# The second and third binary layer by one level of Strassen's product, on eight cores

**Profiler page.** How to read it: one execution, slowest core, us unless ns; L and a number is a source line. 1 busy time by engine, 2 the same in 40 slices (tenths; PEclk the granted TensorE clock), 3 DMA queues, 4 the chain that set the end, 5 groups by cost and what they waited for, 6 DMA issues and landing times.

```text
span 1723.8 us, 19272 instructions; the slowest of 8 cores (1706.6 to 1723.8 us)
## 1 busy us (share of the span) xinstructions
PE 1668.9 (97%) x7824; PEld 756.5 (44%) x7824; DVE 481.0 (28%) x636; ACT 355.6 (21%) x381; POOL 100.5 (6%) x86
## 2 busy tenths in 40 slices
PE   3998999999899999999999999999999999999998
PEld 2443444444344444444444444444444444444443
DVE  5129887899760000000000112330000000000010
ACT  2216675667300000000010001330000000000000
POOL 2001111111000000000011110000000000001010
PEclk9999788899999999999999999999999999999999
DMA  8904114111261111111122332240111111123241
GB/s 199 175 24 118 30 38 69 43 31 32 92 196 39 48 37 37 37 37 37 37 86 86 110 98 56 75 128 25 37 43 44 37 37 37 37 61 110 61 145 38
DMA packets 48662, 116.69 MB, mean 68 GB/s; under 512 B 5312, under 2 KB 21824, under 8 KB 48448
## 3 DMA queue, kind: packets, MB, share of 16 engines
q1 hardware_dynamic: 41376, 92.39, 18.0%
q0 software_dynamic: 4896, 14.69, 5.4%
q10 hardware_dynamic: 2304, 8.39, 1.5%
HBM read 113.36 MB, written 16.78 MB: 75 GB/s over the span
## 4 chain that ended last, share of the span: by engine, by line
PE 88%; DVE 6%; issue 3%; ACT 1%; DMA 1%; DVEq 0%; SPq 0%; ACTq 0%
PE ps L433 64%; PE ps L322 11%; PE ps L383 5%; PE ps L390 2%; PE ps L419 2%; DVE mem L688 2%; PE ps L340 2%; PE ps L348 2%; DVE w L648 1%; DVE wo_sb L708 1%; PE ps L311 0%; DVE n L675 0%; DVE bnd L683 0%; DVE stats_sb L604 0%; DMA xt<-x_tm 0%
## 5 line engine op out<-in xcount | busy, mean ns | idle before, releaser
L433 PE MATMUL ps<-h_sb,kr 128*128 128x512 f16 x5120 | 1105.4, 379 | 2.2 <-DVE po L744 2.2
L433 PEld LDWEIGHTS ps<-h_sb,kr 128*128 128x128 fp8e4 x5120 | 500.9, 98 | 606.5 <-issue 2.6
L448 ACT ACTIVATE h_sb<-ps,tcols_sb 128x1024 f16<-128x1024 f32 x128 | 142.5, 1113 | 1043.9 <-PE ps L433 825.1
L760 DVE TENSOR_SCALAR kr<-kr 128x1024 int32<-128x1024 int32 x80 | 61.3, 768 | 894.7 <-DMA kr<-k1t 692.3
L322 PE MATMUL ps<-xn_sb,w 128*128 128x512 f16 x1024 | 234.5, 390 | 8.8 <-ACT h_sb L448 7.1
L322 PEld LDWEIGHTS ps<-xn_sb,w 128*128 128x128 fp8e4 x1024 | 101.9, 100 | 137.5 <-issue 39.0
L383 PE MATMUL ps<-xn_sb,kq_sb 128*128 128x512 f16 x512 | 128.7, 410 | 1.3 <-issue 1.3
L825 POOL TENSOR_TENSOR accb<-accb,xr 128x1024 f32<-128x1024 f32 x16 | 37.6, 2348 | 1205.0 <-DMA xr<-x_fm 1205.0
L383 PEld LDWEIGHTS ps<-xn_sb,kq_sb 128*128 128x128 bf16 x512 | 52.6, 104 | 68.5 <-issue 38.6
L688 DVE TENSOR_TENSOR_SCAN mem<-mask_sb,bnd 128x1024 f32<-128x1024 bf16 x32 | 74.1, 2316 | 5.4 <-DVE bnd L683 5.2
L390 PE MATMUL ps<-xn_sb,wv 128*128 128x512 f16 x256 | 67.0, 410 | 0.0
(11 more groups left out here) (79 smaller groups left out, 517.2 us busy)
## 6 DMA issues: line engine op xcount, KB each, us to landing
kr<-k1t SPq DMA_DIRECT2D x64, 512.0 KB, 3.8
xt<-x_tm SPq DMA_DIRECT2D x16, 512.0 KB, 9.6
k0r<-k0t SPq DMA_DIRECT2D x64, 128.0 KB, 2.3
k0r<-k0b SPq DMA_DIRECT2D x64, 128.0 KB, 3.2
acc_d<-ob SPq DMA_DIRECT2D x8, 1024.0 KB, 5.1
kr<-k2t SPq DMA_DIRECT2D x16, 512.0 KB, 4.9
accb<-acc_d SPq DMA_DIRECT2D x16, 512.0 KB, 5.9
xr<-x_fm SPq DMA_DIRECT2D x16, 512.0 KB, 7.0
```

What stands on the lines that cost most here:

```text
L433: mm = e.matmul(ps[:, half * 512:half * 512 + 512], lhsT=w[:, kc, :], rhs=h[:, kc, half * 512:half * 512 + 512], start=(kc == 0), stop=(kc ...
L448: e.activation(out, bank(key), AF.Relu, scale=scale).then_inc(drained[U[key][1]], 1)
L760: e.tensor_scalar(w, w, 7, PM1, op0=ALU.logical_shift_left, op1=ALU.bitwise_xor).then_inc(r_kr, 1)
```

**Timings so far.**

| | us |
|---|---|
| time, median of 3 runs | 1718.35 (1713.88 to 1718.73) |
| the profiled execution's own time | 1725.43 |
| its span on the slowest core | 1723.8 |
| TensorE matmuls, busy | 1668.9 (97%) |
| VectorE, busy | 481.0 (28%) |
| ScalarE, busy | 355.6 (21%) |
| GpSimd, busy | 100.5 (6%) |

**Task.**

```python
xn = layernorm(x)                                  # x: 16384 x 1024
out = x + (xn + attention(xn)) + ffn(xn)           # attention: phase binding, cumulative sums of 64 tokens, layernorm, Wo

def ffn(x):                                        # kernels are booleans: true is +1, false is -1
    h = s0 * conn_dense(k0, concat([x, -x]))       # k0: 2048 x 4096
    h = relu(h) * 2
    h = s1 * conn_dense(k1, h)                     # k1: 4096 x 4096
    h = relu(h) * 2
    return s2 * conn_dense(k2, h)                  # k2: 4096 x 1024
```

**Modification.** Layers 2 and 3 are cut in two along tokens, inner dimension and output features. The seven products of Strassen's scheme, in Winograd's form, replace the eight half-size ones: a pair of output blocks, i and i + 16 (i + 4 in layer 3), now takes seven products of 16 matmuls. VectorE builds four combinations of the hidden values once per layer and group (T1 overwrites a quadrant of the hidden values, T2, T3 and T4 have buffers of their own). The weight combinations are built for every pair, five of seven codes on VectorE and two (P6, P3) on GpSimd. ScalarE copies P1 and P3 out of PSUM, VectorE adds the rest up. To make room, the second group's xn goes to DRAM and comes back during layer 3 of group 0, and six weight buffers become two. The rest of the diff moves buffers and semaphores.

```diff
-H2_SCALE = 1.0 / 256.0
+MP1 = 0x38383838
+SUM = 0xC0C0C0C0 - (1 << 32)
+H2_SCALE = 1.0 / 1024.0
...
+PRODUCTS = ("P1", "P2", "P3", "P7", "P5", "P6", "P4")
+NPAIR = {"l1": 16, "l2": 4}
+PAIRS = [(_l, _g, _i) for _g in range(2) for _l in ("l1", "l2") for _i in range(NPAIR[_l])]
+PAIR_N = {_p: _j for _j, _p in enumerate(PAIRS)}
...
+    T_sb = {(ly, t): sb(f"{ly}_T{t}", [128, 16, 512], F16, O_T[ly][t - 2]) for ly in O_T for t in (2, 3, 4)}
+    wp8 = {p: sb(f"w_{p}", [128, 16, 128], FP8, O_TMP + 2048 * i)
+           for i, p in enumerate(("P1", "P2", "P3", "P7", "P5", "P6", "P4"))}
+    raw = [sb(f"raw{i}", [128, 32, 128], U8, O_TMP + 14336 + 4096 * i) for i in range(2)]
...
+    def operand(layer, prod, kc):
+        h = hid[layer]
+        if prod in ("P1", "P5"):
+            return h[:, kc, 0:512] if prod == "P1" else h[:, kc, 512:1024]
+        if prod in ("P2", "P3"):
+            return h[:, 16 + kc, 0:512] if prod == "P2" else h[:, 16 + kc, 512:1024]
+        return T_sb[layer, {"P6": 2, "P7": 3, "P4": 4}[prod]][:, kc, :]
...
-        def layer(name, gr, m, h, below):
-            key = (name, gr, m)
-            n = kr_n[key]
-            e.wait_ge(r_kr, n + 1)
-            ps = take(e, key)
-            w = kr[n % NKR][:].bitcast(FP8)
-            for half in range(2):
-                for kc in range(32):
-                    if m == 0 and half == 0 and (kc == 0 or kc >= 28):
-                        emptied(e, (below, gr, max(kc, 27)))
-                    mm = e.matmul(ps[:, half * 512:half * 512 + 512], lhsT=w[:, kc, :],
-                                  rhs=h[:, kc, half * 512:half * 512 + 512], start=(kc == 0), stop=(kc == 31))
-            mm.then_inc(filled[U[key][1]], 1)
-        for gr in range(2):
-            if gr:
+        for j, (layer, gr, i) in enumerate(PAIRS):
+            if (layer, gr, i) == ("l1", 1, 0):
+                e.wait_ge(d_xnb, 16)
                 for m in range(32):
                     layer0(gr, m)
-            for m in range(32):
-                layer("l1", gr, m, h1, "l0")
-            for m in range(8):
-                layer("l2", gr, m, h2, "l1")
+            for prod in PRODUCTS:
+                key = (layer, gr, i, prod)
+                e.wait_ge(r_w8[prod], j + 1)
+                ps = take(e, key)
+                for kc in range(16):
+                    if i == 0 and layer == "l1" and prod == "P1" and kc == 0:
+                        for m in range(28 if gr else 31, 32):
+                            emptied(e, ("l0", gr, m))
+                    if i == 0 and layer == "l2" and prod in ("P1", "P2") and kc >= 14:
+                        e.wait_ge(r_h2, relus(j) - (7 if kc == 14 and prod == "P1" else 3 if prod == "P1" else 0))
+                    if i == 0 and prod in ("P7", "P5", "P6", "P4"):
+                        t = {"P7": 3, "P5": 1, "P6": 2, "P4": 4}[prod]
+                        e.wait_ge(r_T[t], 16 * (2 * gr + (layer == "l2")) + kc + 1)
+                    mm = e.matmul(ps, lhsT=wp8[prod][:, kc, :], rhs=operand(layer, prod, kc),
+                                  start=(kc == 0), stop=(kc == 15))
+                mm.then_inc(filled[U[key][1]], 1)
...
+        def copy_out(key, out, scale):
+            full(e, key)
+            e.activation(out[:], bank(key), AF.Identity, scale=scale).then_inc(drained[U[key][1]], 1)
...
+            copy_out(key + ("P1",), su, 1.0 if layer == "l1" else tcol("fin"))
+            copy_out(key + ("P3",), s3, 1.0 if layer == "l1" else tcol("fin"))
+            if layer == "l1":
+                emptied(e, key + ("P2",))
+                e.activation(h2[:, i, 0:512], c11[:], AF.Relu, scale=tcol("sgh")).then_inc(r_h2, 1)
+                e.wait_ge(r_c12, j + 1)
+                e.activation(h2[:, i, 512:1024], su[:], AF.Relu, scale=tcol("sgh")).then_inc(r_h2, 1)
+                emptied(e, key + ("P5",))
+                e.activation(h2[:, 16 + i, 512:1024], s3[:], AF.Relu, scale=tcol("sgh")).then_inc(r_h2, 1)
+                emptied(e, key + ("P4",))
+                e.activation(h2[:, 16 + i, 0:512], sw[:], AF.Relu, scale=tcol("sgh")).then_inc(r_h2, 1)
+            else:
+                e.wait_ge(r_out, outs(j))
+                for k in range(2):
+                    m, sl = i + 4 * k, 2 * (i % 2) + k
+                    e.dma_start(out_d[m * 128:m * 128 + 128, gr * GT:gr * GT + GT], accb[sl][:]).then_inc(d_out[sl], 16)
...
-        def signs(n):
-            e.wait_ge(d_kr[n % NKR], 16 * (n // NKR + 1))
-            w = kr[n % NKR][:].bitcast(I32)
-            e.tensor_scalar(w, w, 7, PM1, op0=ALU.logical_shift_left, op1=ALU.bitwise_xor).then_inc(r_kr, 1)
+        def words(ap):
+            return ap.rearrange("p k n -> p (k n)").bitcast(I32)
+        a11, a12, a21, a22 = [words(raw[k // 2][:, 16 * (k % 2):16 * (k % 2) + 16, :]) for k in range(4)]
+        w8 = {p: words(wp8[p][:]) for p in wp8}
+        def slot_free(j, prod):
+            if j:
+                full(e, PAIRS[j - 1] + (prod,))
+        def code_sign(j, prod, bits, code):
+            slot_free(j, prod)
+            e.tensor_scalar(w8[prod], bits, 7, code, op0=ALU.logical_shift_left,
+                            op1=ALU.bitwise_xor).then_inc(r_w8[prod], 1)
+        def code_two(j, prod, s_, t_, n, last):
+            slot_free(j, prod)
+            e.tensor_tensor(w8[prod], s_, t_, op=ALU.bitwise_xor).then_inc(r_bits, 1)
+            e.wait_ge(r_bits, 4 * j + n + 1)
+            e.scalar_tensor_tensor(w8[prod], t_, 1, w8[prod], op0=ALU.logical_shift_left,
+                                   op1=ALU.bitwise_or).then_inc(r_bits, 1)
+            e.wait_ge(r_bits, 4 * j + n + 2)
+            e.tensor_scalar(w8[prod], w8[prod], 6, last, op0=ALU.logical_shift_left,
+                            op1=ALU.bitwise_xor).then_inc(r_w8[prod], 1)
+        def code_a(j):
+            e.wait_ge(d_raw[0], 16 * (j + 1))
+            if j:
+                e.wait_ge(r_w8["P6"], j)
+                e.wait_ge(r_w8["P3"], j)
+            code_sign(j, "P1", a11, PM1)
+            code_sign(j, "P2", a12, PM1)
+        def code_s3(j):
+            e.wait_ge(d_raw[1], 16 * (j + 1))
+            code_two(j, "P7", a11, a21, 0, 0)
+        def code_s1(j):
+            code_two(j, "P5", a21, a22, 2, SUM)
+        def code_minus_a22(j):
+            code_sign(j, "P4", a22, MP1)
+        def operands(layer, gr, part):
+            h = hid[layer]
+            base = 16 * (2 * gr + (layer == "l2"))
+            for k in range(16):
+                b11, t1, b21, b22 = h[:, k, 0:512], h[:, k, 512:1024], h[:, 16 + k, 0:512], h[:, 16 + k, 512:1024]
+                t2, t3, t4 = [T_sb[layer, t][:, k, :] for t in (2, 3, 4)]
+                if part == 3:
+                    if layer == "l2":
+                        if k == 0:
+                            full(e, ("l1", gr, 15, "P4"))
+                        e.wait_ge(r_h2, 64 * gr + 4 * k + 4)
+                    elif k == 0:
+                        for m in range(28 if gr else 31, 32):
+                            emptied(e, ("l0", gr, m))
+                    e.tensor_tensor(t3, b22, t1, op=ALU.subtract).then_inc(r_T[3], 1)
+                elif part == 1:
+                    e.wait_ge(r_T[3], base + k + 1)
+                    e.tensor_tensor(t1, t1, b11, op=ALU.subtract).then_inc(r_T[1], 1)
+                elif part == 2:
+                    e.wait_ge(r_T[1], base + k + 1)
+                    e.tensor_tensor(t2, b22, t1, op=ALU.subtract).then_inc(r_T[2], 1)
+                else:
+                    e.wait_ge(r_T[2], base + k + 1)
+                    e.tensor_tensor(t4, t2, b21, op=ALU.subtract).then_inc(r_T[4], 1)
...
+            if n == 27:
+                code_a(0)
             if n == 29:
-                signs(0)
+                code_s3(0)
+                code_s1(0)
+                code_minus_a22(0)
...
+            if key[0] == "l1":
+                return e.tensor_tensor(out[:], bank(key), other[:], op=ALU.add)
+            return e.scalar_tensor_tensor(out[:], bank(key), tcol("fin"), other[:], op0=ALU.mult, op1=ALU.add)
+        def add_half(n, half, block):
...
+            a = accb[n % 4][:, half * 512:half * 512 + 512]
+            e.tensor_tensor(a, a, block[:], op=ALU.add).then_inc(r_out, 1)
...
+            n = 8 * gr + 2 * i
+            more = j + 1 < len(PAIRS)
+            if i == 0:
+                operands(layer, gr, 3)
+                operands(layer, gr, 1)
+            emptied(e, key + ("P1",))
+            plus(key + ("P2",), c11, su).then_inc(drained[U[key + ("P2",)][1]], 1)
+            if layer == "l2":
+                e.wait_ge(r_xres, n + 2)
+                emptied(e, key + ("P2",))
+                add_half(n, 0, c11)
+            if more:
+                code_a(j + 1)
+            if i == 0:
+                operands(layer, gr, 2)
+            if i == 0:
+                operands(layer, gr, 4)
+            if more:
+                code_s3(j + 1)
+                code_s1(j + 1)
```

(112 more changed lines are left out.)

145 lines of the change are left out of this document (77 added, 68 removed).

**Predicted.** The prediction took TensorE to bound the two changed layers: 1718 us less 138 for removed matmuls, plus 59 (44 first pairs, 3 entry, about 12 residual), gave 1640 us. It predicted 1642 us, range 1605 to 1712.

**After the run.** Faster: a run takes 2.9% less time than it did.

The changed kernel takes 1667.14 us (median of 4 runs, lowest 1662.47) beside 1716.12 us before (4 runs). The ratio is 0.9707, 95% interval 0.9689 to 0.9725: 2.9% faster. In some executions of any of these kernels one die is granted a lower clock and takes longer (one of the four here took 1843.37 us); ratios leave those out. The profiled execution took 1662.47 us, its span on the slowest core (core 6) is 1660.9 us, and the cores lie between 1641.5 and 1660.9 us.

A forecast was written before the change was run, and what follows sets the result against it.

The forecast's parts named there:

- the sum: Whole kernel: 1718 us before, less 138 for matmuls removed, plus 59 of added waits, written as 1640 us.
- The matmuls removed: Layers 2 and 3 on TensorE: 640 of 5,120 matmuls go, at 0.216 us each, saving 138 us.
- VectorE's load in a steady pair: Steady pairs: VectorE needs about 10 to 12 us for codes and combinations, which fits in the pair's 24.2 us.
- GpSimd's ring: Each pair: four products (13.8 us) plus GpSimd's P6 and P3 codes (8.7 us), 22.5 to 23.5 us, under 24.2.
- The rival to the forecast: GpSimd codes slower on 8-bit floats: 7.5 us an operation, ring 29 us in 40 pairs, about 1745 us; slower given 0.17.
- First pairs: First pair of each layer run: late tiles lose 4 to 5 us, P3 of the second pair 6 or 7; four times 11.
- 12 for the residual: VectorE waits for the residual's loads behind the 2 MB reload of xn: about 12 us.
- Entry: At the entry: 3 us added.
- No lower clock: Granted clock expected no lower: it was 0.92 from 150 to 600 us, with VectorE 70% busy, and 1.00 in the layers.

**Why the time came out above the sum, and the forecast still held.**

**What set the time.** Strassen's product removed 640 of the 5,120 matmuls of layers 2 and 3, 138 us, and the kernel gained 49 us (1716.1 to 1667.1; ratio 0.9707). On the slowest core 85 us of the 138 came back as waits and their after-effects between the first matmul of layer 2 and the last of layer 3, 58 of them in the two short runs of layer 3 (34.3 and 23.4 us, one in each group of 1,024 tokens). The main cause there is order: VectorE waits for the residual (7.6 us), then for the next pair's weight bytes (14.8 us, loaded behind the residual and, in group 0, behind six loads of layer 1's weights), and only then builds the tiles (the combinations of hidden values, T2 and T4) that TensorE stands for (23.6 us idle). Putting the bytes first and the tiles ahead of the residual's wait, with the same work, brought the ratio from 0.9707 to 0.9576 (0.9551 to 0.9602), 22 us. Beside the order, VectorE and GpSimd hold each other up: a sum of the residual that GpSimd begins amid VectorE's tiles hardly advances until they are done, which in group 1 made one sum 8.7 us long instead of 2.3, with the bytes' load waiting behind it.

**The matmuls removed, 138 us: right.** Each still takes 0.216 us (320 us of steady pairs, all busy at clock 1.00). With the operand tiles and the layer-3 waits taken away the layers took 1093 us on a core at a granted clock of 0.99, beside 1078 by the count.

**VectorE's load in a steady pair, 10 to 12 us of 24.2: right in that it fits.** It was busy 172 of 320 us, 13 us a pair, 1 us above the forecast's top. Some of its operations run long beside GpSimd's, two of them by nearly 4 us a pair (2.34 us instead of 0.69, and 2.6 instead of 0.42).

**GpSimd's ring, 4.3 us an operation and 22.5 to 23.5 us in all, under 24.2: right.** An operation on 2,048 8-bit columns took 3.83 and 3.97 us; no steady pair of layer 2 waited. The rival to the forecast, 7.5 us for 8-bit floats, didn't come true. (Its price was also added up wrongly: a ring of 29 us in place of 24.2 for each of 40 pairs is 192 us more than the 1580 us of no wait, about 1770 us and not 1745.)

**First pairs, 11 us each for four: right in total in layer 2, far too little in layer 3.** In the first pair of each run of a layer VectorE must build 64 tiles. The forecast had them at 0.42 us each; they were issued every 0.34 us. In layer 2 TensorE stood 1.2 us for the tiles and lost 3.7 us at VectorE's pace in one group and nothing in the other, and it waited 5.1 and 4.0 us for P3, one of the two codes that GpSimd makes, where 6 or 7 were forecast; the two runs of layer 2 lost 14.9 and 6.8 us, 22 together, just the forecast's 22. That the sum agrees is partly luck: about 7.5 us of it are matmuls at a lower clock, which the forecast had ruled out. In layer 3 they lost 58 us where the sum had 22 for first pairs and 12 for the residual. This is the step that was off by 24 us: the forecast saw the wait for the residual's loads behind the reload of xn, but not that the next pair's bytes were queued behind those loads (and six more) and stood ahead of the tiles in VectorE's order. It also gave the cause to the 2 MB reload: with the reload issued late, the time didn't fall (1666.8 us), and group 1, which has no reload, lost 23.4 us too.

**Entry, 3 us: right.** TensorE waits 4.8 us ahead of its first layer-2 matmul, where it waited 2.2. Not in the sum: behind the last matmul VectorE has more to add up, 3 us more on core 6 (8.1 us to the end of the span, 5.0 before).

**No lower clock: wrong.** In the layers the clock before was 1.00. After, matmuls at the lower level, 1.2 GHz, follow each of TensorE's waits of 3.1 to 23.6 us: the 16 matmuls at 533.2 us, behind a wait of 5.1 us, took 6.17 us where others take 3.62, and the granted clock of 892 to 968 us is 0.82. Of the 85 us, 14 are neither waits nor VectorE's pace, and 13 of them are this. The Trainium skill (TensorE: Matmul & The Clock Gate, What's actually happening) says that idleness throttles the clock to 1.2 GHz and that activity releases it; the trace agrees. So a wait costs more than its length.

**The sum.** 1718 - 138 + 59 is 1639 us (the forecast wrote 1640). The traces have 24 us more in layer 3, and what was not in the sum: 6 us in layer 1 of group 1 (3.1 of them a wait for layer 3's last product to leave PSUM) and 3 us behind the last matmul. On core 6 it closes: a span of 1707.5 us before, less 138, plus 85 in the layers, 3 at the entry and 3 at the end, gives 1660.5 us beside the measured 1660.9. The range of 1605 to 1712 held the result because it was wide enough for a cost one half above the forecast's. The direction held because the 138 us removed were well above even the 91 us that came back, and the one rival that could have turned it, a slow GpSimd, wasn't there.

**What stays open.** Why the loads land so unevenly over the cores (below). Why the changed kernel with only the bytes first gained 9 us and not 20 is answered in the main: on its slowest core the residual came 15.0 us late instead of 7.6, and its loads were issued 5 us later, because the bytes' load ahead of them waits for a code of VectorE's (in group 1 the wait grew from 4.0 to 9.4 us and the loads came 6 us later). Some 2 us stay open. No run moved the bytes ahead of the six loads of layer 1's weights alone, nor kept GpSimd's sums apart from the tiles.

**What to carry to other kernels.**

When a change moves work from TensorE to the engines beside it, the steady state is quickly checked by busy time, but the loss sits where a run begins: write down what each in-order engine and each in-order load queue has ahead of the operation that TensorE needs next, and move every wait that nothing urgent needs (here a residual) behind it. Load what the next tile of work needs before what only the output needs, and look at what the load that you move must itself wait for. Check in the trace whether work moved side by side onto VectorE and GpSimd slows one of them. Count a wait on TensorE as more than its length: here the matmuls behind six waits of 3.1 to 5.1 us took 1.5 to 2.8 us longer each time, at half clock.

**What the runs showed of the hardware.**

VectorE and GpSimd hold each other up in SBUF, in both directions. First, VectorE's 32-bit operations on SBUF alone run long while GpSimd makes its codes; those with one input in PSUM don't. In the changed kernel, by tile (duration in ns: min/median/max):

```profile
L897 DVE TENSOR_TENSOR sum_u<-ps,sum_u x64: 679/683/693, 524.5 to 1531.2; 128x512 f32<-128x512 f32 x64
L936 DVE TENSOR_TENSOR sum_u<-sum_u,sum x40: 692/2341/2633, 526.8 to 1652.1; 128x512 f32<-128x512 f32 x40
```

Both are 512 float32 columns. L897 reads PSUM and one SBUF tile and takes 0.68 us always; L936 reads two SBUF tiles and takes 0.69 us in the last pair, where GpSimd has no codes left to make, and 2.34 in the median, since in the other pairs it falls into GpSimd's code operations. The weight-code operation L819 (one SBUF input) likewise goes from 0.41 to 2.75 us. The Trainium skill (GPSIMD Engine Reference, Specifications) says that GpSimd shares its SBUF interfaces with VectorE, with contention for VectorE's operations with two SBUF inputs or in a two-port mode. The trace agrees for L936, and adds the size, a factor of 3 (7 for L819, whose mode no run shows). In the steady pairs this cost nothing, as VectorE had the time.

Second, a sum of GpSimd's that begins while VectorE is building the 16-bit tiles hardly advances until they are done. The changed kernel on core 6, group 1, and then, in the last line, the kernel with the bytes and the tiles first:

```profile
1542.51 11.02 POOL L985 TENSOR_TENSOR accb<-accb,xr 128x1024 f32<-128x1024 f32 x2 [4.50 <-DMA xr<-x_fm]
1543.58 5.44 DVE L870 TENSOR_TENSOR h_sb<-h_sb 128x512 f16<-128x512 f16 x16
1553.70 0.69 DVE L903 TENSOR_TENSOR accb<-accb,sum 128x512 f32<-128x512 f32 x1 [4.01 <-POOL accb L985]
...
1533.70 14.92 POOL L987 TENSOR_TENSOR accb<-accb,xr 128x1024 f32<-128x1024 f32 x2 [11.98 <-DMA xr<-x_fm]
```

A sum of GpSimd's on 1,024 float32 columns took 2.35 us before the change. The first of the two at 1542.51 took 8.72 us and ended 2.2 us after the last tile; the first at 1533.70 took 12.63 us and again ended 2.2 us after the last tile (tiles were built from 1533.3 to 1544.1). With the tiles left out none took more than 2.80. The tile operations stayed at 0.41 to 0.43 us on both cores. On core 1 of the changed kernel it went the other way: two sums that began right after the first tile took 2.45 and 2.34 us, and VectorE's 16 tiles took 9.77 us instead of 5.44. So the residual's wait of 4.0 us in group 1 of core 6 is mostly not one for its loads: the first had landed at 1542.5 us. And the bytes' load, which stands behind these sums, was issued later for it, about 6 us as an estimate (8.72 less 2.34).

The loads around layer 3 ran at very different rates on two cores of the same execution (885 to 925 us, in 40 slices of 1 us). Core 1:

```profile
GB/s 0 16 0 0 0 180 82 393 360 475 418 299 209 156 381 406 311 328 389 295 45 0 0 12 209 221 307 221 225 362 363 343 413 388 291 29 25 0 0 0
```

Core 6:

```profile
GB/s 0 0 0 16 0 0 0 0 0 262 459 279 328 401 336 229 193 180 205 188 184 193 172 160 168 160 127 184 119 160 180 168 172 160 147 180 176 184 176 212
```

While its loads run, core 1 is mostly above 200 GB/s and reaches 475; core 6 lies mostly between 120 and 230 GB/s from its 17th slice on. TensorE's longest wait for T2 is 14.7 us on core 1 and 23.6 us on core 6, and 2.1 and 11.8 us in group 1, together more than the 17 us between the two cores' layers. In group 1 the engines make the difference larger: on core 1 the loads landed early enough for both sums to go through beside the first tiles, on core 6 the first sum was held up until the second 16 tiles were done. With bytes and tiles put first the cores differ by 3.5 us.
